# Four-layer graph network on one core: loads in pieces, relation counts moved, predicated copies, and gathers paced two back

### What does this kernel compute?

```python
def _gat(x, src, dst, W, a_s, a_d, b, heads, outc):      # layer 0, twice: 3 heads of 32, then 1 of 32; self loops
    h = (x @ W).reshape(N, heads, outc)
    e = leaky_relu((h * a_s).sum(-1)[src] + (h * a_d).sum(-1)[dst], 0.2)
    p = exp(e - segment_max(e, dst)[dst])
    alpha = p / (segment_sum(p, dst)[dst] + 1e-16)
    return segment_sum(h[src] * alpha[:, :, None], dst).reshape(N, heads * outc) + b

def _rgcn(x, src, dst, edge_type, W, root, bias):         # layer 1, twice; 8 relations
    out = x @ root + bias
    for r in range(8):
        mask = edge_type == r
        out += segment_sum(x[src] * mask, dst) / clip(segment_sum(mask, dst), 1) @ W[r]
    return out

def _dynamics(x, src, dst, w):                            # layer 2: adds at src
    xi, xj = x[src], x[dst]
    return 0.1 + x * (1 - x / 5) * (x - 1) + segment_sum(w * xi * xj / (5 + 0.9 * xi + 0.1 * xj), src)

def _relation(h, he, Ws, Wa, weight, w_comp, src, dst, rel_type):   # layer 3; 90 relations from 30 bases
    W_rel = (w_comp @ weight.reshape(16, 30, 16)).reshape(90, 16, 16)
    e = concat([h[src] @ Ws.T, he @ Ws.T, h[dst] @ Ws.T]) @ Wa.T
    return segment_sum(einsum('ei,eio->eo', h[src], W_rel[rel_type]) * e, dst)
```

### What does the change do?

- Every load of the edges that went to 127 partitions goes to 112 and to 15, and the rest of 216 edges is written as eight pieces. The load of x for the dense half of the state, 125 partitions, becomes four column pieces of 112 and 13 partitions, each with its own semaphore and its own wait.
- A gather waits for the gather two in front of it, on two semaphores that take turns; the readers wait for counts on these two. This holds for all stages but the dynamics, whose gathers are mixed with scatters. The scatters of the sort and of the last stage keep the batches.
- The counts of relations per destination leave the node-score stage and run at the start of each relation pass that the helper builds (the first one), relation by relation.
- `EARLY`, the number of columns that are gathered in the node-score stage for the first attention layer, goes from 96 to 56.
- In the attention, relation and last layers, the masked product and its reduction per chunk become a predicated copy into a tile `kept`, which is reduced once at the end.

```diff
+def two_back(engine, landing, s):
+
+    if s >= 2:
+        hold(engine, landing[s % 2], 16 * (s // 2))
+
+
+def landed(engine, landing, n):
+
+    engine.wait_ge(landing[0], 16 * ((n + 1) // 2))
+    if n > 1:
+        engine.wait_ge(landing[1], 16 * (n // 2))
...
-                        act.dma_start(to[0:EP, :], frm[0:EP * T].rearrange("(p t) -> p t", t=T)).then_inc(s_edges, 16)
-                        act.dma_start(to[EP:EP + 1, 0:EREST], frm[EP * T:E].rearrange("(p t) -> p t", p=1)
-                                      ).then_inc(s_edges, 16)
...
+                    MANY = EP // 16 * 16
...
+                        act.dma_start(to[0:MANY, :], by_row[0:MANY]).then_inc(landed, 16)
+                        act.dma_start(to[MANY:EP, :], by_row[MANY:EP]).then_inc(landed, 16)
+                        act.dma_start(to[EP:EP + 1, 0:EREST].rearrange("p (a t) -> p a t", a=8),
+                                      frm[EP * T:E].rearrange("(p a t) -> p a t", p=1, a=8)).then_inc(landed, 16)
+                    by_row = edge_attr_16[0:EP * T].rearrange("(p t) f -> p t f", t=T)
+                    act.dma_start(attr[0:MANY], by_row[0:MANY]).then_inc(s_fields, 16)
+                    act.dma_start(attr[MANY:EP], by_row[MANY:EP]).then_inc(s_fields, 16)
...
                     for s in range(T):
-                        paced(pool, gat_in, s)
+                        two_back(pool, gat_in, s)
                         pool.indirect_dma_start(pay[:, s, 8:PAY], None, x,
                                                 bass.IndirectOffsetOnAxis(gidx[:, s:s + 1], 0)
-                                                ).then_inc(gat_in[s // BATCH], 16)
-                    all_landed(pool, gat_in, 0, T)
+                                                ).then_inc(gat_in[s % 2], 16)
+                    landed(pool, gat_in, T)
...
-        EARLY = 96
+        EARLY = 56
...
-                        if i:
-                            hold(dve, flip_ok, PER * i)
-                        step.link(v.tensor_tensor(marked[:, 0:w], S[:, 1:1 + w, :],
-                                                  bcast(head_end[:, c0:c0 + w].unsqueeze(2), [P, w, SW]), ALU.mult))
-                        step.link(v.tensor_reduce(part[:, i], marked[:, 0:w].rearrange("p q j -> p j q"), AX_X, ALU.add))
+                        step.link(v.copy_predicated(kept[:, 0:w],
+                                                    bcast(head_mask[:, c0:c0 + w].unsqueeze(2), [P, w, SW]),
+                                                    S[:, 1:1 + w, :]))
...
-                            v.tensor_reduce(head[:], part[:].rearrange("p i j -> p j i"), AX_X, ALU.add
+                            v.tensor_reduce(head[:], kept[:].rearrange("p q j -> p j q"), AX_X, ALU.add
                                             ).then_inc(tail_ok, 1)
...
-                    act.wait_ge(x_clear, 1)
-                    act.dma_start(XD[0:NPART], x.rearrange("(p c) f -> p c f", c=C)).then_inc(x_in, 16)
+                    by_part = x.rearrange("(p c) f -> p c f", c=C)
+                    for k in range(4):
+                        piece = slice(C // 4 * k, C // 4 * (k + 1))
+                        act.wait_ge(x_clear, k + 1)
+                        for p0, p1 in ((0, 112), (112, NPART)):
+                            act.dma_start(XD[p0:p1, piece], by_part[p0:p1, piece]).then_inc(x_in[k], 16)
...
+                        if kind == "dense" and k % 5 == 0:
+                            hold(dve, x_in[k // 5], 32)
...
+                        def relation_counts():
+                            v.memset(in_head[:, 0:1], 1.0)
+                            v.memset(in_tail[:, T - 1:T], 1.0)
+                            v.tensor_tensor_scan(in_head[:, 1:T], same[:, 1:T], same[:, 1:T], 1.0, ALU.mult, ALU.mult)
+                            v.tensor_tensor_scan(in_tail[:, T - 2::-1], go_on[:, T - 2::-1], go_on[:, T - 2::-1], 1.0,
+                                                 ALU.mult, ALU.mult)
+                            for r in range(NREL):
+                                here, up, down = spread[:, r % 2], fwd[:, r % 2], bwd[:, r % 2]
+                                step.link(v.tensor_scalar(here, rel_f[:], float(r), None, ALU.is_equal))
+                                v.tensor_tensor_scan(up, same[:], here, 0.0, ALU.mult, ALU.add)
+                                step.link(v.tensor_tensor_scan(down[:, ::-1], go_on[:, ::-1], here[:, ::-1], 0.0,
+                                                               ALU.mult, ALU.add))
+                                v.tensor_copy(ends[:, 0, r:r + 1], up[:, T - 1:T])
+                                v.tensor_copy(ends[:, 1, r:r + 1], down[:, 0:1])
+                                step.link(v.tensor_tensor(total[:], up, down, ALU.add))
...
+                            dve.sem_inc(ends_ok, 1)
+                            hold(dve, carry_ok, 1)
+                            for d, mine in enumerate((in_head, in_tail)):
+                                for r in range(NREL):
+                                    step.link(v.scalar_tensor_tensor(total[:], rel_f[:], float(r), mine[:], ALU.is_equal,
+                                                                     ALU.mult))
+                                    col = 2400 + NREL * d + r
+                                    step.link(v.scalar_tensor_tensor(inv_cnt[:], total[:], ps[:, col:col + 1], inv_cnt[:],
+                                                                     ALU.mult, ALU.add))
...
                         step.link(v.memset(Y[:], 0.0))
+                        relation_counts()
```

More of the change, by code:

```diff
@@ L216, in gnn_kernel @@
             n_loads = [0]
-            n_edges = 16 * 8
+            n_edges = 16 * 12
             n_in = 16 * (16 + 8 + 4 + 1 + 1 + 4 + 1 + 4 + 1 + 2 + 1)
@@ L384, in _ @@
                 def _(act):
+                    MANY = EP // 16 * 16
+                    assert EREST % 8 == 0
                     act.wait_ge(s_cleared, 1)
-                    for to, frm in ((edge_i[:, 1], dst), (edge_i[:, 0], src), (edge_i[:, 2], edge_type_8),
-                                    (edge_i[:, 3], edge_type_90)):
-                        act.dma_start(to[0:EP, :], frm[0:EP * T].rearrange("(p t) -> p t", t=T)).then_inc(s_edges, 16)
-                        act.dma_start(to[EP:EP + 1, 0:EREST], frm[EP * T:E].rearrange("(p t) -> p t", p=1)
-                                      ).then_inc(s_edges, 16)
@@ L391, in _ @@
[L391 to L396, removed]
@@ L397, in _ @@
-                    act.dma_start(attr[EP:EP + 1, 0:EREST], edge_attr_16[EP * T:E].rearrange("(p t) f -> p t f", p=1)
+                    for to, frm, landed in ((edge_i[:, 1], dst, s_edges), (edge_i[:, 0], src, s_edges),
+                                            (edge_i[:, 2], edge_type_8, s_edges), (edge_i[:, 3], edge_type_90, s_edges),
+                                            (weight, edge_weight, s_fields)):
+                        by_row = frm[0:EP * T].rearrange("(p t) -> p t", t=T)
+                        act.dma_start(to[0:MANY, :], by_row[0:MANY]).then_inc(landed, 16)
+                        act.dma_start(to[MANY:EP, :], by_row[MANY:EP]).then_inc(landed, 16)
+                        act.dma_start(to[EP:EP + 1, 0:EREST].rearrange("p (a t) -> p a t", a=8),
+                                      frm[EP * T:E].rearrange("(p a t) -> p a t", p=1, a=8)).then_inc(landed, 16)
@@ L484, in gnn_kernel @@
             out2_s = [sem("out2_0"), sem("out2_1")]
-            gat_in = [sem(f"gat_in{n}") for n in range(T // BATCH)]
+            gat_in = [sem("gat_in0"), sem("gat_in1")]
             with nc.Block() as block:
@@ L896, in gnn_kernel @@
             where = tmp("where", [P, T + 1])
[L897 to L900, removed]
+            area = tmp("area", [P, T, PAY])
+            srt = area[:]
             norm_t = tmp("norm_t", [P, COLS])
@@ L905, in gnn_kernel @@
             in_s, clear_ok, src_ok, trash_ok, step_s = (sem(n) for n in ("in", "clear", "src", "trash", "step"))
-            edge_ok, rows_ok, chain_ok, flip_k, ends_ok, carry_ok = (sem(n) for n in (
-                "edge", "rows", "chain", "flip_k", "ends", "carry"))
+            edge_ok, rows_ok, chain_ok, flip_k = (sem(n) for n in ("edge", "rows", "chain", "flip_k"))
             var_ok, root_ok, norm_ok, flip_ok, copy_ok, prod_ok = (sem(n) for n in (
@@ L910, in gnn_kernel @@
             score_ok, x_in = sem("score"), sem("x_in")
-            gat_in = [sem(f"gat_in{n}") for n in range(EARLY // BATCH)]
+            gat_in = [sem("gat_in0"), sem("gat_in1")]
             with nc.Block() as block:
@@ L927, in _ @@
                     for s in range(EARLY):
-                        paced(pool, gat_in, s)
+                        two_back(pool, gat_in, s)
                         pool.indirect_dma_start(ring1[:, s, :], None, t_gat1,
                                                 bass.IndirectOffsetOnAxis(src_i[:, s:s + 1], 0)
```

(75 more changed lines are left out.)

45 lines of the change are left out of this document (21 added, 24 removed).

### What does the profiler show before the change?

One profiled execution on the slowest core, in us unless ns is written; L12 is line 12 of the kernel. 1 busy time (PEld: TensorE's weight loads), 2 busy tenths in 40 slices (PEclk: granted clock), 3 DMA queues, 4 the chain that ended last, 5 costly groups with the idle time before them and its releaser, 6 DMA issues. The chain is left out here.

```text
span 6856.0 us, 52355 instructions
## 1 busy us (share of the span) xinstructions
PE 2928.7 (43%) x12936; PEld 2258.1 (33%) x12936; DVE 3826.4 (56%) x8905; ACT 1171.8 (17%) x1912; POOL 4394.4 (64%) x3949
## 2 busy tenths in 40 slices
PE   0668899996244413234775455211111100344000
PEld 0357765553133313223665344211111100233000
DVE  1964469996666657773444688633233219688200
ACT  0035554542122213231111111000000000000000
POOL 0677226666788267735773776588888860777776
PEclk9978889997566655555655677555555555677555
DMA  0012122221010022211332122122222223322001
GB/s 28 15 29 65 54 60 67 67 66 54 9 19 18 14 79 59 59 53 52 93 93 92 48 71 69 57 45 40 30 40 38 21 30 142 95 59 59 10 7 43
DMA packets 282741, 350.59 MB, mean 51 GB/s; under 512 B 133227, under 2 KB 204141, under 8 KB 281679
## 3 DMA queue, kind: packets, MB, share of 16 engines
q1 hardware_dynamic: 112158, 295.24, 12.7%
q0 software_dynamic: 169376, 41.40, 7.0%
q10 hardware_dynamic: 910, 10.60, 0.4%
HBM read 231.06 MB, written 122.29 MB: 52 GB/s over the span
## 5 line engine op out<-in xcount | busy, mean ns | idle before, releaser
L750 POOL DMA_INDIRECT t_sort<-pay,c_pos x392 | 405.8, 1035 | 481.3 <-DVE c_pos L816 379.2
L2263 POOL DMA_INDIRECT acc<-l_rows,l_uniq x392 | 630.2, 1608 | 120.9 <-issue 118.3
L1456 POOL DMA_INDIRECT g_ring<-t_gat,idx x392 | 443.2, 1131 | 257.7 <-POOLq L119 114.3
L2304 PE MATMUL ps_l<-l_msg,l_alike 128*128 128x16 f32 x784 | 174.7, 373 | 989.6 <-DVE l_msg L2369 989.6
L2487 POOL DMA_INDIRECT l_ring<-t_last,idx x392 | 376.5, 961 | 329.5 <-ACTq L2482 209.3
L1763 POOL DMA_INDIRECT r_ring<-t_rel,idx x392 | 402.2, 1026 | 253.6 <-POOLq L119 134.4
L2249 POOL DMA_INDIRECT l_ring<-t_mix,idx x392 | 426.5, 1088 | 195.5 <-issue 117.4
L842 PE MATMUL ps_c<-plane,c_hit 128*128 128x400 f32 x1568 | 543.9, 500 | 2.6 <-ACT c_hit L768 2.6
L2039 POOL DMA_INDIRECT r_ring<-t_rel,idx x392 | 387.5, 989 | 219.8 <-issue 106.0
L493 POOL DMA_INDIRECT pay<-in_x,gidx x392 | 421.8, 1076 | 119.3 <-issue 110.5
L2304 PEld LDWEIGHTS ps_l<-l_msg,l_alike 128*128 128x128 f32 x784 | 170.8, 330 | 993.4 <-issue 993.4
(11 more groups left out here) (521 smaller groups left out, 8374.9 us busy)
## 6 DMA issues: line engine op xcount, KB each, us to landing
c_rows_d<-row_dst SPq DMA_DIRECT2D x98, 256.0 KB, 3.3
l_keys<-row_at SPq DMA_DIRECT2D x49, 512.0 KB, 3.8
l_typs<-row_typ SPq DMA_DIRECT2D x49, 512.0 KB, 3.7
g_hs<-t_gat SPq DMA_DIRECT2D x30, 660.0 KB, 4.5
acc<-r_zero SPq DMA_DIRECT2D x60, 320.0 KB
t_rel<-r_row SPq DMA_DIRECT2D x30, 640.0 KB, 3.5
r_hs<-t_rel SPq DMA_DIRECT2D x30, 640.0 KB, 4.3
d_gain<-acc SPq DMA_DIRECT2D x30, 640.0 KB, 5.9
```

The source lines that it names most:

```text
L750: pool.indirect_dma_start(t_sort, bass.IndirectOffsetOnAxis(pos[:, e:e + 1], 0), pay[:, e, :], None).then_inc(sent, 16)
L1456: pool.indirect_dma_start(ring[:, s % (NR * QN), :], None, t_gat2, bass.IndirectOffsetOnAxis(idx2[:, s:s + 1], 0)).then_inc(gat_in[s // BA ...
L2263: pool.indirect_dma_start(acc[r], bass.IndirectOffsetOnAxis(uniq[:, s:s + 1], 0), rows[:, (s // ES) % RR, s % ES, :], None, compute_op=ALU.add
```

### What were the times without the change?

| | before |
|---|---|
| median of 3 runs | 6843.37 us (6839.49 to 6850.85) |
| the profiled execution | 6857.74 us, span 6856.0 us |
| busy: POOL, DVE, PE, ACT | 4394.4, 3826.4, 2928.7, 1171.8 us |
| setup, DVE busy in 0 to 190 us | 32.68 us; DMA engines busy 9%, 27 GB/s |
| POOL, second relation layer (392 gathers) | 387.5 us busy, first start 3748.3, last 4254.0 us |
| POOL, last stage (392 gathers, then 393 scatters) | 376.5 and 377.7 us busy; 5837.4 to 6333.2, 6334.5 to 6830.6 us |
| gathers, from issue to landing, median | 2.3 to 2.5 us |
| DVE waits for the load of x, second attention layer | 45.57 us, until 2468.95; then 6.10 us for the first gathers, at 2482.06 |
| PE waits for gathers, second relation layer | 106.5 us, 9 times |

### What happened to the run time?

New time over old: 1.0837, so slower.

| | before | after |
|---|---|---|
| median of 8 runs | 6852.45 us (6839.49 to 6854.76) | 7423.09 us (7417.49 to 7429.0) |
| ratio to before, 95% interval | | 1.0837 (1.0825 to 1.0849): 8.4% slower |
| the profiled execution, span | 6856.0 us | 7416.0 us |

A forecast was written before the change was run, and what follows sets the result against it. The prediction took setup, the gather loops and VectorE's extra passes over the scanned sums to decide the time: 6,843 - 110 (setup) - 12 (load of x) + 80 (pacing) - 65 (layers), about 6,735 us, between 6,650 and 6,820.

The forecast's parts named there:

- one term of the sum, +80 us: Gather loops: pacing two back raises the period to 1.33 us where gathers bound; plus 80 us booked.
- The step that failed: Gather loops: VectorE starts 2.62 us behind a gather's start, so two in flight allow about 1.31 us per gather.
- three spans: Last stage, second relation layer, and node scores to first attention layer: gathers bound there, 31 us more in each.
- The sentence on the other side: Gathers: landing counted from the 0.95 us instruction's end, period about 1.7 us, near 7,150 us; slower by over 0.2%: 0.10.
- The other terms: Setup minus 110 us, load of x minus 12, all layers' copies and moved counts minus 65.
- The setup: Attribute load of 127 partitions at about 25 GB/s, split into 112 and 15: setup ends near 85 us, minus 110.
- The load of x in pieces: Second attention layer: the 6,250 KB load gains by the split, but the first forty gathers follow right behind; minus 12 us.
- Copies, counts and early gathers: All layers: one of nine reductions remains, relation counts hide behind first gathers, gathers cover much; minus 65 us.

### Why was the prediction wrong?

The forecast was 6,735 us, faster; measured were 7,423 us against 6,852. **The main cause is the new pacing, each gather waiting for the one two in front of it: one term of the sum, +80 us, is +768 us.** With batches of eight put back and all else as changed, the kernel took 6,655.0 us; with the pacing alone, on the kernel before, 7,607.1 us.

The step that failed is the sentence that with two gathers in flight half of 2.62 us, 1.31 us, is about the shortest period, so that 1.33 us adds 0.08 to each of 392 gathers, 31 us in each of three spans (94 in all; 80 were booked). Measured in the last stage were 1.774 us against 1.268. Three things were wrong in it:

- **The turnaround was read at the wrong waiter.** The 2.62 us were from a gather's start to VectorE, whose wait for the gathers is a bare wait; it started 0.32 us after the landing, with only a wait that no longer held (for relation types long there) in between. GpSimd's wait goes through a helper that puts an empty instruction behind it. From start to landing are 2.3 us, and GpSimd started the gather two behind at 3.04 us, 0.74 us after the landing. With that empty instruction dropped, two gathers took 2.58 to 2.65 us, just what I had forecast, and the whole kernel 7,024.1 us: 399 of the 768 us. The idle time says the same. In the five slowed spans (the node scores with the first attention layer, the second one, both relation layers, the last stage) GpSimd's gaps between gathers, beyond 0.30 us each, come to 441 us in gaps under 1 us and 410 in longer ones; without the empty instruction to 129 and 302, with batches of eight to 10 and 1. Not all of it lengthens the kernel.
- **A median is no bound with two in flight.** In the last stage 58 gathers stood 1 us or more, 116 of the 198 us lost there. Most stood for a gather that landed late beside a 512 KB load of relation types: with 47 of the 49 loads left out, 13 such gaps of 33 us remained. The same loads ran before, with eight or more gathers allowed in flight, and one single gap was over 1 us, 1.4 us long. What made gathers late in the other stages was not tried. With three in flight the kernel took 6,807.3 us, with four 6,701.8: depth pays for late landings.
- **More stages became bound by gathers than I booked.** I counted three spans. The second attention layer and the first relation layer, where VectorE had waited 12.1 and 54.3 us for gathers, lost 150 and 163 us to the pacing (after, against all but the pacing): from first to last start over 391 their loops went from 1.50 and 1.33 us per gather to 1.88 and 1.81, VectorE's waits for them grew to 186.6 and 155.6 us, and what had been slack became the limit. Where slack was left, nothing was lost: the first gather, in the dense pass, went from 539.9 to 709.0 us, and that pass with the sort took 1444.4 us instead of 1450.7.

The sentence on the other side had the size (a period of about 1.7 us, 170 us a stage, in three stages) but not the mechanism: it let the landing count from the end of the 0.95 us instruction. Then two gathers could not take less than 0.95 + 2.3 = 3.25 us, and without the empty instruction they took 2.58 to 2.65. That its number came near was luck. I gave it one chance in ten, having read the turnaround from other waiters alone. The trace of before held three rows of GpSimd itself held up by a gather, one of them in the stage that the 2.62 us came from:

```profile
5858.92 0.94 POOL L2487 DMA_INDIRECT l_ring<-t_last,idx  x1 [1.40 <-DMA l_ring<-t_last,idx]
```

This start, like the two others (2446.21 and 2469.99 us), lies 0.74 us behind the landing that freed it, by the times of the semaphore; with 2.3 us to the landing that makes 3.04 us, which is what two gathers then took. Half of it, 1.52, is 0.27 above 1.25 for each gather, not 0.08, and that is before any late landing.

The other terms held together, minus 187 us forecast: all of the change but the pacing is 197.5 us faster than before in the medians and 208.5 in the profiled spans. One by one:

- The setup: minus 110 forecast, minus 129 measured (193.8 to 64.4 us).
- The load of x in pieces: minus 12 forecast. The second attention layer got 43 us shorter. VectorE's wait of 45.57 us for x is gone, its longest wait for the first gathers grew from 6.10 to 27.91 us, and it takes them 54.7 us into the stage instead of 77.3. So some 23 us came with the load, cut short by the gathers as forecast; the rest came behind it, where the copies are.
- Copies, counts and early gathers: minus 65 forecast over all layers. Node scores and first attention layer together gained 67.7 - 48.3 = 19 us: forty gathers moved from one stage into the next, and GpSimd has the same 392 to make in the two together. The two relation layers gained 8 and 3 us, so the counts of 64 us on VectorE (in the changed kernel, from the stage's start to the end of their reciprocal) hid behind the first gathers, for which VectorE had waited 54.3 us before and then not at all.

### What carries over to other kernels?

A limit on transfers in flight is a loop with a length: start to landing, plus the wake of the engine that waits (the time from the landing to its next start), divided by the depth. Take the wake from a row of that same engine in that same wait, and choose the depth for the late landings (look at what other loads share the DMA engines), not for the median; here four in flight came within 47 us of the batches of eight and two cost 768. An empty instruction behind GpSimd's wait showed no cost as long as the wait did not wait, and cost 399 us where it did.

### What did the runs show of the hardware?

- An empty instruction behind GpSimd's wait costs 0.4 to 0.5 us per released gather when the wait holds (3.04 against 2.58 to 2.65 us for two gathers; 0.74 against 0.26 us from landing to start) and nothing visible when it does not (a gap of 0.30 us both ways).
- A gather's landing is 2.3 to 2.4 us from the start of its instruction in the medians of the changed kernel's loops (2.2 at the least and 12.2 at the most in the last stage), of which the instruction on GpSimd is 0.94. The Trainium skill, page "DMA: Bandwidth & Descriptors", section "Anatomy of one DMA — SWDGE (gpsimd) path", gives a fixed cost of some 2.0 us per DMA on this path, most of it the receipt of the write; the landing here is of that size. What follows the landing is not in it: 0.26 us without and 0.74 with the empty instruction until the next gather starts.
- One 512 KB load on another queue can put a gather back: the one shown at 6571.37 us held the gather two behind until 6576.59, 5.2 us from its start instead of 3.0. Of the 2.2 us more, 0.5 are its own longer instruction (1.43 us instead of 0.94).
